# Attention, layer norm and top-2 of 8 experts on one core: normalised tiles by ScalarE, logits of four token tiles in one product, ranking in nine stages, two output queues, other orders

### What does this kernel compute?

```python
# x: (4, 256, 256) f32; ctx: (4, 256, 128); E = 8 experts, K = 2, hidden 128 per expert
def xattn(t, c):                      # t = layernorm(x)
    query = einsum('bnc,dc->bnd', c, Wq) + bq
    key   = einsum('bnc,dc->bnd', c, Wk) + bk
    att   = softmax(einsum('bnd,bmd->bnm', query, key), axis=-1)
    return einsum('bln,bmn->blm', t, att)
def ffn(xt):                          # xt = layernorm(x), as 1024 tokens x 256
    logits = tanh(xt @ Wg1.T) @ Wg2.T
    top_logits, top_idx = top_k(logits, 2)
    scores = zeros_like(logits).at[rows, top_idx].set(softmax(top_logits))
    h    = silu(einsum('td,ehd->teh', xt, Wup) + bup)
    down = einsum('teh,eoh->teo', h, Wdown) + bdown
    return einsum('te,teo->to', scores, down)
x = x + xattn(layernorm(x), ctx)
x = x + ffn(layernorm(x))
```

### What does the change do?

- The normalised tiles (`normalise`) are written by ScalarE as `res * rstd + shift`, one tile at a time, instead of VectorE; GpSimd works out the variance plus epsilon, the negated mean and the shift. `stats1` and `stats2` on VectorE end without their last addition.
- The tanh of the gate lands for each token tile on partitions of its own (tile t at 32t to 32t+7), and one product with a `wg2_t` that holds the weights four times on a block diagonal gives the logits of four tiles, instead of four products.
- The ranking is nine functions with a wait ahead of each instead of behind each; the second half's are placed among `scale` and `h_low`.
- `keep_warm` is 6 products instead of 12. Two of four `wdn_low` go from GpSimd to VectorE. The load of the Silu table stands behind the first two `gate_tanh`.
- The last four stores are issued by two engines in turn, SyncE and ScalarE.
- The lists of all four compute engines are in another order. In TensorE's, `turn_norm(2)` and `turn_score(0)` stand ahead of `up(4)`, `up(8)` and `up(9)` ahead of the low parts of step 0, and some of the later `up` a place earlier or later.

The diff, cut; what is left out are declarations, waits of the same kind and the rest of the orders:

```diff
+WIDE = [P, TT, E, E]
+STAGES = ("keep_logit", "compare", "keep_lower", "differences", "sum_rank", "select", "keep_two", "sum_two")
...
-        wg2_t = sb("wg2_t", [E, E])
+        wg2_t = sb("wg2_t", [P, TT * E])
-        gate_t = sb("gate_t", [E, HT])
+        gate_t = sb("gate_t", [P, P])
...
-                    sp.dma_start(wg2_t[:, :], wg2).then_inc(d_wg2, 16)
+                    sp.wait_ge(wg2_zero, 1)
+                    for t in range(TT):
+                        sp.dma_start(wg2_t[t * Q:t * Q + E, t * E:(t + 1) * E], wg2).then_inc(d_wg2, 16)
...
-            for t in range(TT, 2 * TT):
+            for t in (TT, TT + 2):
                 sp.wait_ge(out_ready, t - TT + 3)
                 sp.dma_start(out[t * P:(t + 1) * P, :], res[:, t, :]).then_inc(d_out, 16)
             sp.wait_ge(d_out, 16 * (2 + TT))
...
+            pool.memset(wg2_t[:, :], 0.0).then_inc(wg2_zero, 1)
+            pool.memset(gate_t[:, :], 0.0).then_inc(gate_zero, 1)
...
-            def rstd_2(b):
+            def rstd_2n(b):
                 t = tiles(b)
-                pool.wait_ge(var2_ready, b + 1)
+                pool.wait_ge(stat2_step, 2 * (b + 1) * BT)
+                pool.tensor_scalar(ve2[:, t], mv2[:, t, 1], 1.0, EPS, ALU.mult, ALU.add).then_inc(ve2_ready, 1)
+                pool.tensor_scalar(nm2[:, t], mv2[:, t, 0], -1.0, 0.0, ALU.mult, ALU.add).then_inc(nm2_ready, 1)
+                pool.wait_ge(ve2_ready, b + 1)
                 pool.tensor_tensor(rstd2[:, t], ve2[:, t], minus_half[:, t], ALU.pow).then_inc(rstd2_ready, 1)
+            def shift_2(b):
+                t = tiles(b)
+                pool.wait_ge(nm2_ready, b + 1)
+                pool.wait_ge(rstd2_ready, b + 1)
+                pool.tensor_tensor(shift2[:, t], nm2[:, t], rstd2[:, t], ALU.mult).then_inc(shift2_ready, 1)
...
             centre(1)
             rstd_1(2)
+            rstd_2n(0)
+            shift_2(0)
+            wup_low(0)
+            rstd_2n(1)
+            shift_2(1)
             centre(2)
-            wup_low(0)
-            rstd_2(0)
             rstd_1(3)
             wup_low(1)
-            rstd_2(1)
             centre(3)
-            wdn_low(0)
-            wdn_low(1)
             wup_low(2)
+            rstd_2n(2)
+            shift_2(2)
+            rstd_2n(3)
+            wup_low(3)
+            shift_2(3)
             wdn_low(2)
-            rstd_2(2)
             wdn_low(3)
-            rstd_2(3)
-            wup_low(3)
...
+            def normalise(b, i):
+                sc.wait_ge(shift2_ready, b + 1)
+                t = b * BT + i
+                nc.scalar.activation(norm[:, t, :], res[:, t, :], ACT.Identity, bias=shift2[:, t:t + 1],
+                                     scale=rstd2[:, t:t + 1]).then_inc(norm_ready[b], 1)
             def gate_tanh(b):
                 sc.wait_ge(gate_done, b + 1)
+                if b == 0:
+                    sc.wait_ge(gate_zero, 1)
                 if b >= HB:
                     sc.wait_ge(logit_done, 1)
-                n = slice(b % HB * S, (b % HB + 1) * S)
-                nc.scalar.activation(gate_t[:, n], bank_g[0:E, n], ACT.Tanh).then_inc(gate_t_ready, 1)
+                for i in range(BT):
+                    t = b % HB * BT + i
+                    nc.scalar.activation(gate_t[t * Q:t * Q + E, :], bank_g[0:E, t * P:(t + 1) * P], ACT.Tanh).then_inc(gate_t_ready, 1)
...
             exp(3, 1)
-            scale_prob(2, 1)
-            silu_table()
+            normalise(0, 0)
+            normalise(0, 1)
             keep_turned(2)
+            wup_high(2)
+            scale_prob(3, 0)
             nT_high(0)
-            wdn_high(0)
-            wdn_high(1)
-            wup_high(2)
+            normalise(1, 0)
+            normalise(1, 1)
             keep_turned(3)
-            wup_high(3)
             nT_high(1)
             gate_tanh(0)
-            wdn_high(2)
             gate_tanh(1)
+            silu_table()
+            wdn_high(0)
             silu(0)
+            normalise(2, 0)
             silu(1)
-            wdn_high(3)
+            gap_tanhs(0)
+            normalise(2, 1)
+            wup_high(3)
             silu(2)
-            gap_tanhs(0)
             silu(3)
-            nT_high(2)
+            score_high(0)
             score_rows(0)
             silu(4)
-            score_high(0)
+            nT_high(2)
+            wdn_high(1)
+            normalise(3, 0)
             silu(5)
+            normalise(3, 1)
+            gate_tanh(2)
             nT_high(3)
             silu(6)
             h_high(0)
-            gate_tanh(2)
             silu(7)
+            wdn_high(2)
+            h_high(1)
+            h_high(2)
             gate_tanh(3)
-            h_high(1)
             silu(8)
-            h_high(2)
             h_high(3)
             h_high(4)
-            gap_tanhs(1)
             h_high(5)
...
+            for t in (TT + 1, TT + 3):
+                sc.wait_ge(out_ready, t - TT + 3)
+                sc.dma_start(out[t * P:(t + 1) * P, :], res[:, t, :]).then_inc(d_out, 16)
...
-                    keep_warm(12)
+                    keep_warm(6)
...
-                pe.wait_ge(gate_t_ready, HB * (h + 1))
+                pe.wait_ge(gate_t_ready, TT * (h + 1))
                 if h == 0:
-                    pe.wait_ge(d_wg2, 16)
-                for t in range(TT):
-                    mm = nc.tensor.matmul(bank_g[:, t * E:(t + 1) * E], gate_t[:, t * P:(t + 1) * P], wg2_t[:, :],
-                                          start=True, stop=True)
-                mm.then_inc(logit_done, 1)
+                    pe.wait_ge(d_wg2, 16 * TT)
+                nc.tensor.matmul(bank_g[:, 0:TT * E], gate_t[:, :], wg2_t[:, :],
+                                 start=True, stop=True).then_inc(logit_done, 1)
...
             up(3)
-            up(4)
             turn_norm(2)
             turn_score(0)
+            up(4)
             up(5)
+            up(6)
+            gate(2)
             turn_norm(3)
-            up(6)
+            bias_rows(0)
             up(7)
-            bias_rows(0)
-            gate(2)
+            up(8)
             down_high(0)
             gate(3)
-            up(8)
-            logits(1)
+            up(9)
             down_low(0)
             down_high(1)
+            logits(1)
...
-            steps = [0]
             def then(ins):
-                steps[0] += 1
                 ins.then_inc(gate_step, 1)
-                dve.wait_ge(gate_step, steps[0])
+            def after(stage, h):
+                dve.wait_ge(gate_step, len(STAGES) * h + STAGES.index(stage) + 1)
...
-            def rank_experts(h):
-                wide = [P, TT, E, E]
+            def keep_logit(h):
                 dve.wait_ge(logit_done, h + 1)
+                then(nc.vector.tensor_copy(logit[:, :, :], bank_g[:, 0:TT * E].rearrange("p (t e) -> p t e", e=E)))
+            def compare(h):
                 if h == 0:
                     dve.wait_ge(consts_ready, 3)
-                then(nc.vector.tensor_copy(logit[:, :, :], bank_g[:, 0:TT * E].rearrange("p (t e) -> p t e", e=E)))
-                then(nc.vector.tensor_tensor(ge[:, :, :, :], logit[:, :, :].unsqueeze(2).to_broadcast(wide),
-                                             logit[:, :, :].unsqueeze(3).to_broadcast(wide), ALU.is_ge))
+                after("keep_logit", h)
+                then(nc.vector.tensor_tensor(ge[:, :, :, :], logit[:, :, :].unsqueeze(2).to_broadcast(WIDE),
+                                             logit[:, :, :].unsqueeze(3).to_broadcast(WIDE), ALU.is_ge))
+            def keep_lower(h):
+                after("compare", h)
...
-            def normalise(b):
-                dve.wait_ge(rstd2_ready, b + 1)
-                for i in range(b * BT, (b + 1) * BT):
-                    nc.vector.tensor_scalar(norm[:, i, :], res[:, i, :], mv2[:, i, 0:1], rstd2[:, i:i + 1],
-                                            ALU.subtract, ALU.mult).then_inc(norm_ready[b], 1)
+            def wdn_low(n):
+                e = slice(2 * n, 2 * n + 2)
+                dve.wait_ge(wdn_hi_ready, n + 1)
+                nc.vector.tensor_tensor(wdn_lo[:, e], wdn_in[:, e], wdn_hi[:, e].bitcast(F32), ALU.subtract).then_inc(wdn_lo_ready[n], 1)
...
             add_mix(0)
-            inverse(2, 1)
+            stats2(0)
             row_max(3, 0)
             row_max(3, 1)
-            stats2(0)
-            stats1(3)
+            inverse(2, 1)
+            scale_prob(2, 1)
+            inverse(3, 0)
             add_mix(1)
-            normalise(0)
-            inverse(3, 0)
             stats2(1)
             inverse(3, 1)
-            scale_prob(3, 0)
+            bd_parts()
             scale_prob(3, 1)
             nT_low(0)
-            normalise(1)
+            stats1(3)
             add_mix(2)
             nT_low(1)
+            stats2(2)
             add_mix(3)
-            stats2(2)
+            keep_logit(0)
+            compare(0)
...
+            gap(0)
```

(182 more changed lines are left out.)

### Where does the old version spend its time?

One profiled execution on the slowest core, in us unless ns is written; L12 is line 12 of the kernel. 1 busy time (PEld: TensorE's weight loads), 2 busy tenths in 40 slices (PEclk: granted clock), 3 DMA queues, 4 the chain that ended last, 5 costly groups with the idle time before them and its releaser, 6 DMA issues.

```text
span 81.3 us, 1443 instructions
## 1 busy us (share of the span) xinstructions
PE 74.7 (92%) x476; PEld 64.4 (79%) x476; DVE 57.4 (71%) x150; ACT 43.1 (53%) x87; POOL 22.7 (28%) x45
## 2 busy tenths in 40 slices
PE   4999999947999999699999999999999999999940
PEld 4987777646897788388887998998889899999930
DVE  0028989999977999993495799970751997596360
ACT  1457988796992344379465703476353315663000
POOL 6020787879999708700000000000000000000000
PEclk9999999999999999999999999999999999999999
DMA  0899999940000000004999930006999963000024
GB/s 13 224 222 229 342 411 394 407 171 4 0 0 0 4 0 0 0 0 97 198 187 261 202 97 0 0 0 142 193 189 272 194 186 124 0 0 12 0 95 163
DMA packets 6599, 10.22 MB, mean 126 GB/s; under 512 B 808, under 2 KB 3520, under 8 KB 6592
## 3 DMA queue, kind: packets, MB, share of 16 engines
q1 hardware_dynamic: 6304, 9.99, 45.6%
q10 hardware_dynamic: 288, 0.14, 0.6%
HBM read 4.89 MB, written 1.05 MB: 73 GB/s over the span
## 4 chain that ended last, share of the span: by engine, by line
PE 72%; DVE 22%; issue 1%; DVEq 0%
PE bank_up L509 19%; PE bank_dn L638 14%; PE bank_up L521 4%; PE bank_mix L638 3%; PE bank_pT L686 3%; PE bank_pT L638 3%; DVE res L815 3%; PE bank_dn L530 3%; PE bank_nT L638 3%; PE bank_g L638 3%; PE bank_nT L578 3%; PE bank_g L509 3%; DVE stat L823 2%; DVE ve L829 2%; PE bank_dn L558 2%; PE bank_mix L558 2%
## 5 line engine op out<-in xcount | busy, mean ns | idle before, releaser
L391 ACT ACTIVATE h_hi<-scaled 128x512 fp32r<-128x512 f32 x16 | 10.0, 629 | 12.8 <-DVE scaled L886 10.3
L383 ACT ACTIVATE act<-bank_up,cols_in 128x512 f32<-128x512 f32 x16 | 10.8, 684 | 7.4 <-PE bank_up L509 7.4
L886 DVE TENSOR_TENSOR scaled<-score_all,act 128x512 f32<-128x512 f32 x16 | 10.6, 686 | 4.5 <-ACT act L383 4.5
L893 DVE TENSOR_TENSOR h_lo<-scaled,h_hi 128x512 fp32r<-128x512 f32 x16 | 10.8, 689 | 3.7 <-ACT h_hi L391 3.5
L509 PE MATMUL bank_up<-nT_hi,wup_hi 128*128 128x512 f32 x32 | 12.8, 401 | 0.0
L509 PE MATMUL bank_up<-nT_lo,wup_hi 128*128 128x512 f32 x32 | 12.6, 393 | 0.0
L509 PE MATMUL bank_up<-nT_hi,wup_lo 128*128 128x512 f32 x32 | 12.5, 391 | 0.0
L638 PE MATMUL bank_dn<-wdn_hi,h_hi 128*128 128x256 f32 x32 | 8.1, 283 | 0.0
L638 PE MATMUL bank_dn<-wdn_lo,h_hi 128*128 128x256 f32 x32 | 8.0, 280 | 0.0
L509 PEld LDWEIGHTS bank_up<-nT_hi,wup_lo 128*128 128x128 f32 x32 | 6.0, 188 | 1.4
L509 PEld LDWEIGHTS bank_up<-nT_hi,wup_hi 128*128 128x128 f32 x32 | 6.0, 188 | 1.0
(11 more groups left out here) (130 smaller groups left out, 172.4 us busy)
## 6 DMA issues: line engine op xcount, KB each, us to landing
score_all<-score_t SPq DMA_DIRECT2D x16, 256.0 KB, 5.0
res<-in_x_tok SPq DMA_DIRECT2D x4, 256.0 KB, 6.1
xt_in<-in_x_t SPq DMA_DIRECT2D x4, 256.0 KB, 6.7
wup_in<-in_wup SPq DMA_DIRECT2D x2, 512.0 KB, 6.6
wdn_in<-in_wdn SPq DMA_DIRECT2D x2, 512.0 KB, 7.2
out<-res SPq DMA_DIRECT2D x2, 256.0 KB, 3.2
out<-res SPq DMA_DIRECT2D x4, 128.0 KB, 1.8
ctx_in<-in_ctx_t SPq DMA_DIRECT2D x3, 128.0 KB, 3.8
```

The source lines that it names most:

```text
L383: nc.scalar.activation(act[:, i % HS], bank_up[i % 2][:, :], ACT.Silu, bias=bup[:, i % E:i % E + 1]).then_inc(act_ready, 1)
L391: nc.scalar.activation(h_hi[:, i % NB], scaled[:, i % NB], ACT.Copy).then_inc(h_hi_ready, 1)
L886: nc.vector.tensor_tensor(scaled[:, i % NB], score_all[:, h, e], act[:, i % HS], ALU.mult).then_inc(scaled_ready, 1)
L893: nc.vector.tensor_tensor(h_lo[:, i % NB], scaled[:, i % NB], h_hi[:, i % NB].bitcast(F32), ALU.subtract).then_inc(h_lo_ready, 1)
```

### How fast was the old version?

| | |
|---|---|
| time, median of 3 runs | 83.89 us (83.34 to 83.91) |
| the profiled execution, its own time | 83.35 us |
| its span in the profile | 81.3 us |
| granted TensorE clock, mean | 1.0 (of 2.4 GHz) |
| PE (TensorE products) busy | 74.7 us, 92% |
| DVE (VectorE) | 57.4 us, 71% |
| ACT (ScalarE) | 43.1 us, 53% |
| POOL (GpSimd) | 22.7 us, 28% |

### What happened to the run time?

The edit saved 4.1% of the run time.

The kernel after takes 81.33 us (median of 4 runs, 80.13 to 82.67) where the kernel before takes 83.75 us. The comparison of runs with runs gives a ratio of 0.959, interval 0.952 to 0.966: 4% faster, 3.4 us. In a second series it took 80.82 us (79.43 to 81.33), ratio 0.951 (0.938 to 0.963). The ratios leave out executions that ran over 1.5% longer than the fastest of the same kernel, two of four in either series, so that the medians of all four show a smaller gain in the first series, 2.4 us.

A forecast was written before the change was run, and what follows sets the result against it. The prediction took TensorE to bound the kernel and summed 0.7 (second product) + 0.2 (first product) + 0.9 (waits) + 0.2 (end) = 2.0 us off 83.9 us, so 81.9 us, range 80.4 to 83.9 us.

The forecast's parts named there:

- TensorE bounds this kernel, and time can come only from vanished products, its waits ahead of 35 us, and the ends: Whole kernel: TensorE is busy 92% of the span, without a gap from 35 to 77 us; up steps get no cheaper.
- I count 0.9 us of the 2.3 us of waits: TensorE's waits ahead of 35 us, 1.2 us for normalised tiles and 1.1 us for a scaled probability: 0.9 us saved.
- The second half's product brings 0.7 us: Second half's logits, in TensorE's stretch without gaps: one product for four takes 0.7 us straight off.
- The first half's brings 0.2 us: First half's logits: same saving, but TensorE waits there anyway for the normalised tiles, so 0.2 us counted.
- ScalarE, busy 53%, can write them earlier: Normalised tiles at TensorE's waits: ScalarE can write them earlier than VectorE, the reason behind the 0.9 us.
- It writes the tiles at 32.85 us, behind the whole ranking: Second of two places where TensorE waits for tiles: VectorE is the chain, writing them at 32.85 us after the ranking.
- A second queue spares perhaps 0.2 us: End of the kernel: stores follow the last addition from one queue; a second queue saves perhaps 0.2 us.
- The way to the other side, that ScalarE's list holds the up steps: Gapless stretch: ScalarE releases accumulators or turned tiles late, 1 us stalls in three or four places, 85.2 us; slower by over 1%: 0.14.

The follow-up runs named there:

- The kernel with VectorE's tiles placed later: The kernel after with normalised tiles written by VectorE again, those of batch 3 behind the low part of batch 2 in its list: 81.55 us, ratio 0.968.

### Why was the prediction wrong?

It forecast the right side and too little: 81.9 us from 80.4 us up, where the ratio gives 80.3 us (83.75 us times 0.959). Its sum was 2.0 us, the measured gain 3.4 us.

**The main cause of the gain** is that TensorE reaches the turn of batch 2 (the products that transpose its normalised tiles) 1.8 us earlier (25.5 us behind the first energy product instead of 27.3 us, the up step that moved behind this turn left out), because its 2.3 us of waits for VectorE's normalised tiles and a probability are gone. The rebuilt lists of the engines, with the additions that moved to GpSimd, brought 1.1 us of that, and ScalarE writing the tiles brought 0.6 us on top. Behind that turn came 1.1 us from the single logits product of the second half and 0.4 us from the rest. By shares of the whole stretch from the first energy product to the last addition, the lists brought 1.4 us, the product 1.2 us and the tiles 0.7 us, 3.3 us of 3.3 us measured. By the ratios alone the lists brought 1.2 us, with an interval of 0.3 to 2.1 us, so which share is the largest is not shown.

- "TensorE bounds this kernel, and time can come only from vanished products, its waits ahead of 35 us, and the ends": this held in the main. 1.8 us came ahead of the turn of batch 2 and 1.5 us behind it; an up step of the second half still takes 1.4 us. About 0.4 us behind the turn has no term in the sum.
- "I count 0.9 us of the 2.3 us of waits": this is the step that failed most. The waits are gone and 1.8 us came of them. The forecast wrote off 1.4 us for ScalarE's new work and GpSimd's longer chain without a row that priced it.
- "The second half's product brings 0.7 us": too little by 0.4 us. Its own time fell from 0.98 us to 0.14 us, and with four products put back into the new kernel the stretch behind the turn of batch 2 took 1.0 to 1.2 us longer.
- "The first half's brings 0.2 us": it brought less than 0.1 us, but for another reason than TensorE's wait for tiles. In the new kernel TensorE doesn't wait for tiles there; it stands idle about 0.9 us among the up steps beside it, where the chain of waits runs through ScalarE's list, and with four products put back the turn of batch 2 stood where it was (25.5 us). In the old lists it brought nothing either: there the wait for the tiles of batch 2 grew from 0.73 to 1.75 us.
- "ScalarE, busy 53%, can write them earlier": this failed as a reason. Moved alone into the kernel before, at one set of places in ScalarE's list, the tiles made it slower, 85.91 us, ratio 1.025: ScalarE's list was held 1.6 us for GpSimd's shift, and the mix of batch 3 waited 1.6 us for a copy behind it. A busy share of 53% says nothing on where in a list there is room. And most of what the tiles cost on VectorE was their place: put back into the new kernel they cost 1.9 us, and 0.7 us with those of batch 3 one place later.
- "It writes the tiles at 32.85 us, behind the whole ranking": right, but rows on that chain were not asked why they were long. An addition of two elements took 1.22 us, the selection 0.93 us and the tile 1.33 us, each beside a GpSimd subtraction; their like took 0.17, 0.19 and about 0.4 us without one. The Trainium skill, "SBUF — State Buffer", section "SBUF: two separate sides", states that a GpSimd instruction and a VectorE instruction exclude each other for the whole instruction when VectorE's runs in a mode that uses two ports, or has two SBUF inputs and GpSimd's reads SBUF. By that rule the selection, with two SBUF inputs, could not end before the subtraction beside it, and the trace agrees: 32.18 us against 32.13 us. The other two have one tensor input, and no run shows the mode that they ran in; they ended 0.03 us and 0.16 us behind their subtractions.
- "A second queue spares perhaps 0.2 us": 0.3 us where its stores landed in time, from tails of 2.3 us against 2.6 us. In two of five profiles with two queues the stores of the second landed late and the tail was 3.5 and 4.4 us, in none of five with one, so a gain is not shown.
- The way to the other side, that ScalarE's list holds the up steps, shows in the new kernel at one place: ahead of the turn of batch 2, behind the Silu table load, TensorE takes 6.65 us for 5.7 us of work, and that is where the first half's saving went. As a loss it was the outcome of the move of the tiles alone.

### What carries over to other kernels?

Where engines work in-order lists, price a rewrite together with its place: an instruction on a half-idle engine holds all behind it, and the same move cost 2 us in one order and brought 0.7 us in another. A product that vanishes ahead of a wait for another engine brings nothing; look where the next wait is before counting it. Ahead of a wait on VectorE, look for instructions far longer than their size and for a GpSimd instruction that ends when they end. When executions scatter, compare traces from a point behind the start to the last computation, so that start and stores don't hide the difference.

### What did the runs show of the hardware that was not expected?

The same four passes of the first query and key product took 1.18 us in the chain of before and 2.04 us in that of after, both behind the same 24 warming products and with a granted clock that reads 1.00 (start, us, what; before, then after):

```profile
3.78 1.18 PE bank_up L521 x4
```

```profile
3.78 2.04 PE bank_up L566 x4
```

Over the ten traces of all kernels the first energy product started between 5.67 and 7.29 us, a scatter of 1.6 us that follows no kernel: the kernel after started it at 6.57 and 6.92 us, and kernels with the old lists at 5.67, 6.13 and 7.29 us. What sets it in one execution was not tried.

In the profile of after the span ended about 2 us late, with 9 GB/s moved over its last 2.9 us; the second profile of the same kernel shows nothing of it. It was the two stores issued by ScalarE that took 3.0 us to land, against 1.9 us for SyncE's. The kernel with VectorE's tiles placed later showed the same, 2.5 us against 1.9 us. All five profiles with one queue have these stores land in 1.8 us. That points at the second queue, in two of five profiles; the cause is open.
